# Convolution taps as 64-row tiles, a stride-2 layer by image pairs, and a reordered attention in a hybrid block on one Trainium2 core

## The chip, the core and the metric

The kernel runs on one core of a Trainium2 chip. TensorE (PE in the profile; its weight loads are PEld) multiplies matrices into PSUM, VectorE (DVE) and ScalarE (ACT) move and change data, GpSimd (POOL) does little here, and SyncE (SP) issues most of the transfers. The metric is the device time of one execution in microseconds (us), lower is better.

## What is computed

The input is a batch of 4 images of 32 channels and 16 x 16 pixels. The reference runs a channel attention block, a small convolution network with two stride-2 stages and two upsampling stages, then a token attention, a mixture of experts, a second token attention and a second mixture. Cut to the parts that the change touches:

```python
def basic_block(x, w1, w2, stride=1, ds=None):
    out = jax.nn.relu(conv3(x, w1, stride) * BN_S)
    out = conv3(out, w2, 1) * BN_S
    identity = conv1x1(x, ds, stride) * BN_S if ds is not None else x
    return jax.nn.relu(out + identity)
x = basic_block(x, e0b0c1, e0b0c2)
x = basic_block(x, e0b1c1, e0b1c2)
f0 = x
x = basic_block(x, e1b0c1, e1b0c2, stride=2, ds=e1b0ds)
x = basic_block(x, e1b1c1, e1b1c2)
...
scores = jnp.einsum('bqd,bkd->bqk', inputs, inputs)
weights = jax.nn.softmax(scores, axis=-1)
out = jnp.einsum('bqk,bkd->bqd', weights, inputs)
```

## The kernel before

All engines are programmed by hand: each has one list of instructions in the order of the code, and semaphores tie them together. Nothing is scheduled by a planner.

**The convolutions.** A map of 16 x 16 pixels is held with 4 groups of 32 partitions: group j holds the columns whose number is j modulo 4, with the 32 channels inside. A 3 x 3 convolution is then three taps (dy = 0, 1, 2), and for each tap one product per output group j: 128 partitions in, 32 rows out (`tap_rows`, L796), written to the PSUM partitions `rows(j)`. Four products with different output groups lie side by side in the array. Everything is fp32, and the trace shows each fp32 product as two passes (MATMUL records), each with its own weight load; so one layer of one image pair is 12 products and 24 passes.

An output group at the edge needs its neighbour's column one place to the left or right. So each wide map is stored twice: copy 0 in place, copy 1 shifted for half of the groups (`inner`, L228, and `moved`, L255). `window` (L767) picks the copy that an output group reads: groups 1 and 2 read copy 0, groups 0 and 3 read copy 1. After each layer the result is taken out of PSUM (an eviction) four times: VectorE writes the lower 64 partitions of both copies (L405 and L407, for the input map L397), ScalarE the upper 64 (L614 and L616, L606).

The layers of size 16 run as two units, one for each pair of images (`PAIRS`): e0b0c1, e0b0c2, e0b1c1, e0b1c2, each first for pair 0 and then for pair 1. In a second convolution of a block (a name that ends in c2) the unit begins with one product by `ident_bn` of 128 x 128, which adds the block's input (L791). The stride-2 layer e1b0c1 makes maps of size 8 and is one unit for all four images. It waits for the evictions of both pairs; it and the other layers that read a map of size 8 start with the groups that read copy 0, before copy 1 is written (L817 to L822). After each small layer TensorE multiplies constants (`keep_warm`), which has no use but to keep TensorE busy.

**The transfer for the residual.** When the channel attention is done (x1), SyncE issues 16 small transfers that rearrange it into `x1_cols` (L308). VectorE adds them to the output of e0b1c2 as `base` (L418, four instructions). In VectorE's list these stand between the eviction of e1b0c1 and that of e1b0c2, behind a wait for all 16 transfers (L415, semaphore `cols_in`).

**The token attentions.** `attention` on TensorE (L865) computes scores for 4 images, runs 2 warm-ups, and multiplies probabilities by values: image by image (b = 0 to 3), for each half of the queries (qh) two products that add up over the key halves (h). All products of an image write the same 32 PSUM partitions. ScalarE makes the probabilities: image 0 in two halves by h, images 1 and 2 whole, image 3 in two halves by qh, so a unit of `PARTS` = 6 signals. VectorE sums them (`den`, L470). The attention is used twice (39 to 43.5 us and 58 to 62.7 us). Before each transposition of a layer norm (`turn`, L858) stand warm-ups, 3, 6, 7 and 6 of them.

Of the kernel before, what the change touches and what calls it, by code (L numbers as in the profile page):

```python
# [72 lines left out]
LN_WARM_UPS = 3, 6, 7, 6  # L73
TOP_WARM_UPS, HOP_WARM_UPS, OUT_WARM_UPS, ATT_WARM_UPS, GATE_WARM_UPS, GATE_T_WARM_UPS = 5, 1, 1, 2, 5, 1
# [4 lines left out]
def build(nc, first, attn_vo, conv_w, gate_w, gate_b, w1, b1, w2, b2, router_w, router_b, expert_w, out):  # L79
    with ExitStack() as ctx:  # L80
# [126 lines left out]
        moved_dve, moved_act = sem("moved_dve"), sem("moved_act")  # L207
# [47 lines left out]
        def moved(name, size, sl, part):  # L255
            k = 0 if part == LOWER else 1
            return maps[name][part, 1, sl, 1:size + 1, k:k + size // J]

        def rows(b):
            return slice(C * b, C * b + C)  # L260

# [75 lines left out]
        def _(dve):  # L337
# [56 lines left out]
            for u, sl in enumerate(PAIRS):  # L394
                dve.wait_ge(gn_mm, u + 1)
                for to in (inner("gn", H, LOWER)[:, sl], moved("gn", H, sl, LOWER)):
                    last = dve.tensor_copy(to, columns(gn_bank[u][LOWER, 0:2 * S], sl, H))  # L397
# [68 lines left out]
            def attention(i, src, dst, ready):  # L466
                for b in range(B):
# [101 lines left out]
        def _(act):  # L569
# [33 lines left out]
            for u, sl in enumerate(PAIRS):  # L603
                act.wait_ge(gn_mm, u + 1)
                for to in (inner("gn", H, UPPER)[:, sl], moved("gn", H, sl, UPPER)):
                    last = act.activation(to, columns(gn_bank[u][UPPER, 0:2 * S], sl, H), ACT.Copy)  # L606
                last.then_inc(gn_act, 1)
            for i, (name, size, stride) in enumerate(CONVS):
                if not shifted(size // stride):
                    continue  # L610
                for u in range(len(units_of(size // stride))):
                    ps, sl, o, n = conv_out(i, u)
                    act.wait_ge(conv_mm, conv_done(name, u))
                    act.activation(inner(name, o, UPPER)[:, sl], columns(ps[UPPER, 0:n], sl, o), ACT.Relu, scale=BN  # L614
                                   ).then_inc(conv_act, 1)
                    act.activation(moved(name, o, sl, UPPER), columns(ps[UPPER, 0:n], sl, o), ACT.Relu, scale=BN  # L616
                                   ).then_inc(moved_act, 1)
# [70 lines left out]
        def _(pe):  # L688
# [88 lines left out]
            def conv(i, u):  # L777
# [10 lines left out]
                if name.endswith("c2"):  # L788
                    s_src, s_size, s_stride = CONVS[i - 2][0] if i > 1 else "gn", *CONVS[i - 1][1:]
                    if s_stride == 1:  # L790
# [74 lines left out]
            def attention(i, n):  # L865
# [188 lines left out]
```

## Time and profile before

| what | us |
|---|---|
| median of 3 runs (lowest, highest) | 77.17 (76.66, 77.72) |
| the profiled execution | 76.92 |
| its span from first to last instruction | 75.1 |
| left around the span | 1.8 |
| busy: PE, PEld, DVE, ACT | 64.2, 43.0, 40.3, 29.6 |

Where the span goes: transfers in, channel attention and group norm until 17.5 us; the size-16 layers until 25.5; the small layers and the upsampling until 36; first attention until 43.5; first mixture until 56; second attention until 62.7; second mixture and the output until 75.1.

How to read the rows further down. A timeline row gives start and length in us, engine, line, operation, output <- input, the tile of the array for PE (partitions in * rows out, so 128*32 is a tile of 32 output rows), the shape, and how many instructions are merged in the row. In brackets stands the idle time of the engine before it and what ended that. Passes overlap: a row of 24 passes that lasts 0.87 us holds six steps of four passes side by side. A row of stretches gives the length, then for PE, PEld, DVE, ACT and POOL the busy time with the number of instructions, then the granted TensorE clock (1.00 is 2.4 GHz), the share of the DMA engines and GB/s.

### The profile page before, as it was taken

How to read it: one execution, taken by the hardware profiler on the slowest of the kernel's cores; microseconds unless marked ns; L12 is line 12 of the kernel's file. 1: busy time of each engine (PE TensorE's matmuls, PEld its weight loads, DVE VectorE, ACT ScalarE, POOL GpSimd, SP SyncE). 2: the span in 40 equal slices, each digit the busy share in tenths (PEclk: the TensorE clock that was granted, in tenths of full speed). 3: DMA queues.
4: the chain of work that ended last, by engine and by line, in shares of the span. 5: the costliest groups of instructions: out<-in, count | busy, mean ns of one | idle time of the engine just before them, and what ended most of it. 6: DMA issues, size and time to landing. Idle time of an engine off the chain costs nothing.

```text
span 75.1 us, 2351 instructions
## 1 busy us (share of the span) xinstructions
PE 64.2 (85%) x952; PEld 43.0 (57%) x964; DVE 40.3 (54%) x170; ACT 29.6 (39%) x104; POOL 6.7 (9%) x24
## 2 busy tenths in 40 slices
PE   5999999968999788887859987979886998989970
PEld 2266755436687558565635853737552595465960
DVE  3014994735554462412643986562166198679950
ACT  3420997135443332100338525184714662425000
POOL 5991000000000000000000000000000000002400
PEclk9999999999999999999999999999999999999999
DMA  0999999400000000000000000000000000000011
GB/s 3 287 357 386 383 378 365 135 9 13 13 18 18 13 9 4 9 0 0 9 0 0 0 0 0 0 0 9 0 0 0 0 9 0 0 0 0 4 29 41
DMA packets 4382, 4.69 MB, mean 62 GB/s; under 512 B 1555, under 2 KB 3348, under 8 KB 4372
## 3 DMA queue, kind: packets, MB, share of 16 engines
q1 hardware_dynamic: 4082, 4.36, 17.2%
q10 hardware_dynamic: 290, 0.20, 0.9%
q8 instruction: 7, 0.11, 0.7%
q14 instruction: 3, 0.02, 0.1%
HBM read 4.29 MB, written 0.13 MB: 59 GB/s over the span
## 4 chain that ended last, share of the span: by engine, by line
PE 66%; DVE 14%; issue 6%; ACT 6%; DMA 4%; DVEq 0%; ACTq 0%
PE psum L690 59%; DMA first_s<-first_dram 4%; PE psum L706 3%; PE psum L862 2%; DVE rest L539 1%; ACT ln_log L622 1%; DVE best L526 1%; PE psum L891 1%; DVE ln_stats L445 1%; DVE nrm L453 1%; DVE n_t L458 1%; ACT prob L660 1%; ACT att_cols L649 1%; DVE t L517 1%; DVE att L382 1%
## 5 line engine op out<-in xcount | busy, mean ns | idle before, releaser
L690 PE MATMUL psum<-const-bfloat16-1.0 128*128 128x512 bf16 (+1 forms) x66 | 19.7, 401 | 1.3 <-PEq L1047 0.8
L690 PEld LDWEIGHTS psum<-const-bfloat16-1.0 128*128 128x128 bf16 x78 | 7.4, 105 | 8.3 <-issue 4.6
L470 DVE TENSOR_REDUCE den<-probs 128x2 f32<-128x512 f32 x8 | 4.9, 680 | 3.5 <-ACT probs L637 3.5
L622 ACT ACTIVATE ln_log<-ln_stats,eps 128x4 f32<-128x4 f32 x8 | 2.2, 299 | 10.9 <-DVE ln_stats L445 10.9
L326 POOL MEMSET best<- 128x48 f32 x1 | 0.1, 138 | 61.3 <-DVE best L526 61.3
L690 PEld LDWEIGHTS psum<-probs,nrm 128*32 128x32 f32 x64 | 4.4, 109 | 0.9 <-issue 0.9
L690 PE MATMUL psum<-probs,nrm 128*32 128x128 f32 x64 | 4.9, 275 | 0.0
L585 ACT ACTIVATE probs<-psum,negmax 128x256 f32<-128x256 f32 x8 | 3.7, 482 | 0.0
L690 PE MATMUL psum<-map_e0b1c,bd 128*32 128x128 f32 (+1 forms) x80 | 3.0, 269 | 0.7 <-DVE map_e0b1c L405 0.5
L690 PE MATMUL psum<-ident,weighed 128*128 128x128 f32 x24 | 3.1, 285 | 0.2 <-DVE weighed L551 0.2
L690 PE MATMUL psum<-map_e0b0c,bd 128*32 128x128 f32 x96 | 3.2, 274 | 0.0
L690 PEld LDWEIGHTS psum<-ident,weighed 128*128 128x128 f32 x24 | 2.9, 191 | 0.5 <-DVE weighed L551 0.4
L361 DVE TENSOR_REDUCE negmax<-psum 128x2 f32<-128x512 f32 x4 | 2.6, 683 | 1.0 <-PE psum L690 1.0
L690 PE MATMUL psum<-n_t 32*128 32x256 f32 x32 | 2.3, 398 | 0.9 <-DVE n_t L458 0.9
L706 PE MATMUL psum<-ident,probs 128*128 128x128 f32 x16 | 3.0, 286 | 0.1
L690 PEld LDWEIGHTS psum<-map_e0b0c,bd 128*32 128x32 f32 x96 | 2.5, 108 | 0.5 <-DVE map_e0b0c L405 0.2
L690 PEld LDWEIGHTS psum<-map_e0b1c,bd 128*32 128x32 f32 x80 | 2.0, 109 | 1.2 <-issue 1.0
L706 PEld LDWEIGHTS psum<-ident,probs 128*128 128x128 f32 x16 | 1.8, 140 | 1.3 <-ACT probs L585 0.9
L405 DVE TENSOR_SCALAR map_e0b0c<-psum 64x128 f32<-64x128 f32 x4 | 1.1, 282 | 2.4 <-PE psum L690 2.4
L356 DVE TENSOR_SCALAR q<-psum,first_s 128x128 f32<-128x128 f32 x2 | 0.6, 347 | 3.3 <-PE psum L690 3.3
L637 ACT ACTIVATE probs<-psum 128x256 f32<-128x256 f32 x4 | 1.5, 383 | 2.0 <-PE psum L690 1.9
L453 DVE TENSOR_TENSOR nrm<-ln_c,ln_rstd 128x128 f32<-128x128 f32 x8 | 2.0, 288 | 0.6
(185 smaller groups left out, 120.3 us busy)
## 6 DMA issues: line engine op xcount, KB each, us to landing
bd<-conv_w_dram SPq DMA_DIRECT2D x10, 192.0 KB, 4.0
bd<-conv_w_dram SPq DMA_DIRECT2D x4, 256.0 KB, 4.6
first_s<-first_dram SPq DMA_DIRECT2D x1, 258.0 KB, 3.3
w1s<-w_dram SPq DMA_DIRECT2D x1, 256.0 KB
w2s<-w_dram SPq DMA_DIRECT2D x1, 256.0 KB
expert_ws<-expert_w_dram SPq DMA_DIRECT2D x1, 256.0 KB
x_cols<-x SPq DMA_DIRECT2D x16, 8.0 KB, 1.8
attn_vos<-attn_vo_dram ACTq DMA_DIRECT2D x1, 128.0 KB, 3.5
```

The source lines that it names most:

```text
L361: dve.tensor_reduce(negmax[:, b], scores(b)[:].rearrange("p (h n) -> p h n", h=HALF), AX.X, ALU.max, negate=True).then_inc(max_ready, 1)
L382: dve.tensor_tensor(att[:, i], pv_bank[h][:, 0:128], rden[:, i], ALU.mult).then_inc(dve_step, 1)
L405: dve.tensor_scalar(inner(name, o, LOWER)[:, sl], columns(ps[LOWER, 0:n], sl, o), BN, 0.0, ALU.mult, ALU.max).then_inc(conv_dve, 1)
L445: dve.bn_stats(ln_stats[:, h, 2 * j:2 * j + 2].rearrange("p u s -> p (u s)"), src[h][:, 2 * j:2 * j + 2].rearrange("p u c -> p c u")).then ...
L453: dve.tensor_tensor(nrm[i][:, B * h:B * h + B, :], ln_c[:, h], spread(ln_rstd[:, h]), ALU.mult).then_inc(n_ready, 1)
L470: dve.tensor_reduce(den[:, :, b], probs[:, b], AX.X, ALU.add).then_inc(dve_step, 1)
L585: act.activation(probs[:, b, h, :], image_scores(b, h), ACT.Exp, bias=negmax[:, b, h:h + 1], accum_out=prob_sums[:, b, h:h + 1]).then_inc( ...
L622: act.activation(ln_log[:, h], ln_stats[:, h, :, 2], ACT.Ln, scale=1.0 / C, bias=eps[:, 0:1]).then_inc(act_step, 1)
L637: act.activation(probs[:, 0, h], token_scores(0, h), ACT.Exp, scale=scale).then_inc(att_probs, 1)
L690: return pe.matmul(o, w, r, start=start, stop=stop, skip_group_check=True)
L706: last = pe.transpose(to[:, width * j:width * j + 128], probs[:, b, h, 128 * j:128 * j + 128], ident[:])
L862: pe.transpose(turned_n[i][h][:, 128 * h:128 * h + 128], nrm[i][:, B * h:B * h + B, :].rearrange("p b c -> p (b c)"), ident[:]).then_inc(n ...
```

## The change

1. Maps of size 16 that are read with stride 1 (`gn`, e0b0c1, e0b0c2, e0b1c1: `two_sided`) are stored so that copy 0 serves the output groups 0 and 1 together and copy 1 the groups 2 and 3. A tap is then two products of 64 output rows, not four of 32, and the product by `ident_bn` becomes two of 64 rows.
2. For this the four groups lie at different offsets, and an eviction of such a map takes three instructions on VectorE (64, 32 and 32 partitions) and three on ScalarE (32, 32 and 64), not two and two.
3. The semaphores `moved_dve` and `moved_act` are gone: a layer waits for all of its input's eviction. The layers that read a map of size 8 no longer start early on copy 0.
4. The stride-2 layer e1b0c1 runs pair by pair: 12 products of 32 columns for pair 0, which need only pair 0's map, then 12 for pair 1 (before: 12 products of 64 columns for all images).
5. In the attention TensorE starts image 0 with its first key half and alternates images 2 and 3 at the end; VectorE sums image 0 in two halves. One of two warm-ups is dropped in each attention, and one of six before the last layer norm's transposition.

```diff
-LN_WARM_UPS = 3, 6, 7, 6
-TOP_WARM_UPS, HOP_WARM_UPS, OUT_WARM_UPS, ATT_WARM_UPS, GATE_WARM_UPS, GATE_T_WARM_UPS = 5, 1, 1, 2, 5, 1
+LN_WARM_UPS = 3, 6, 7, 5
+TOP_WARM_UPS, HOP_WARM_UPS, OUT_WARM_UPS, ATT_WARM_UPS, GATE_WARM_UPS, GATE_T_WARM_UPS = 5, 1, 1, 1, 5, 1
...
+        def two_sided(name):
+            return name in ("gn", "e0b0c1", "e0b0c2", "e0b1c1")
+
+        def places(name, size, sl, part):
+            def place(p, copy, k):
+                return p, maps[name][p, copy, sl, 1:size + 1, k:k + size // J]
+
+            if not two_sided(name):
+                return [place(part, 0, 0), place(part, 1, 0 if part == LOWER else 1)]
+            if part == LOWER:
+                return [place(part, 0, 0), place(rows(0), 1, 0), place(rows(1), 1, 1)]
+            return [place(rows(2), 0, 0), place(rows(3), 0, 1), place(part, 1, 1)]
...
-                        dve.tensor_scalar(inner(name, o, LOWER)[:, sl], columns(ps[LOWER, 0:n], sl, o), BN, 0.0, ALU.mult,
-                                          ALU.max).then_inc(conv_dve, 1)
-                        dve.tensor_scalar(moved(name, o, sl, LOWER), columns(ps[LOWER, 0:n], sl, o), BN, 0.0, ALU.mult,
-                                          ALU.max).then_inc(moved_dve, 1)
+                        for p, to in places(name, o, sl, LOWER):
+                            last = dve.tensor_scalar(to, columns(ps[p, 0:n], sl, o), BN, 0.0, ALU.mult, ALU.max)
+                        last.then_inc(conv_dve, 1)
...
+                    elif two_sided(s_src):
+                        for k, to in enumerate((LOWER, UPPER)):
+                            mm(ps[to, 0:n], ident_bn[:, to], maps[s_src][:, k, sl, 1:1 + size, k:k + size // J], stop=False)
...
-                        pe.wait_ge(conv_act, wide_done(src, v))
-                        tap_rows((1, 2) if stride == 1 else (1, 3), (0,))
-                        pe.wait_ge(moved_dve, wide_done(src, v))
-                        pe.wait_ge(moved_act, wide_done(src, v))
-                        tap_rows((0, 3) if stride == 1 else (0, 2), (0,))
-                        last = tap_rows(range(J), (1, 2))
+                if two_sided(src):
+                    for dy in range(3):
+                        for k, to in enumerate((LOWER, UPPER)):
+                            last = mm(ps[to, 0:n], bd[:, first + dy, to], maps[src][:, k, sl, dy:dy + size, k:k + size // J],
+                                      start=(dy == 0 and not name.endswith("c2")), stop=(dy == 2))
+                elif size == H and stride == 2:
+                    for v, pair in enumerate(PAIRS):
+                        pe.wait_ge(conv_dve, conv_done(src, v))
+                        pe.wait_ge(conv_act, wide_done(src, v))
+                        for dy in range(3):
+                            for j in range(J):
+                                last = mm(ps[rows(j), n // 2 * v:n // 2 * v + n // 2], bd[:, first + dy, rows(j)],
+                                          window(src, size, pair, dy, stride, j), start=(dy == 0), stop=(dy == 2))
...
-                for b in range(B - 1):
-                    pe.wait_ge(att_probs, PARTS * i + b + 2)
+                for h in range(HALF):
+                    pe.wait_ge(att_probs, PARTS * i + h + 1)
                     for qh in range(HALF):
-                        values(qh, b)
+                        values(qh, 0, (h,))
+                pe.wait_ge(att_probs, PARTS * i + 3)
                 for qh in range(HALF):
-                    pe.wait_ge(att_probs, PARTS * i + B + qh + 1)
-                    values(qh, B - 1).then_inc(att_pv, 1)
+                    values(qh, 1)
+                pe.wait_ge(att_probs, PARTS * i + 4)
+                values(0, 2)
+                pe.wait_ge(att_probs, PARTS * i + 5)
+                for h in range(HALF):
+                    values(1, 2, (h,))
+                    last = values(0, 3, (h,))
+                last.then_inc(att_pv, 1)
+                pe.wait_ge(att_probs, PARTS * i + 6)
+                values(1, 3).then_inc(att_pv, 1)
```

How the lists move, at three places. First TensorE's list from e0b0c2 (the first c2 layer) to the first unit of e0b1c1, before (the trace shows two passes for each product; `bd` are the tap weights, `map_gn` is the network's input):

```order
L690 MATMUL psum<-map_gn,ident_bn 128x128 [waits conv_in1]
L690 MATMUL psum<-map_e0b0c,bd 32x128 [waits moved_act,moved_dve,conv_dve]
L690 MATMUL psum<-map_e0b0c,bd 32x128 x11
L690 MATMUL psum<-map_gn,ident_bn 128x128
L690 MATMUL psum<-map_e0b0c,bd 32x128 [waits moved_act,moved_dve,conv_dve]
L690 MATMUL psum<-map_e0b0c,bd 32x128 x11
L690 MATMUL psum<-map_e0b0c,bd 32x128 [waits moved_dve,moved_act,conv_dve,conv_in2]
L690 MATMUL psum<-map_e0b0c,bd 32x128 x11
```

The same place after the change:

```order
L700 MATMUL psum<-map_gn,ident_bn 64x128 [waits conv_in1]
L700 MATMUL psum<-map_gn,ident_bn 64x128
L700 MATMUL psum<-map_e0b0c,bd 64x128 [waits conv_act,conv_dve]
L700 MATMUL psum<-map_e0b0c,bd 64x128 x5
L700 MATMUL psum<-map_gn,ident_bn 64x128 x2
L700 MATMUL psum<-map_e0b0c,bd 64x128 [waits conv_act,conv_dve]
L700 MATMUL psum<-map_e0b0c,bd 64x128 x5
L700 MATMUL psum<-map_e0b0c,bd 64x128 [waits conv_act,conv_dve,conv_in2]
L700 MATMUL psum<-map_e0b0c,bd 64x128 x5
```

A unit's 12 products of 32 rows are 6 of 64, and the product by the identity has the same tile shape as the taps beside it.

Second, TensorE's list at the stride-2 layer e1b0c1, before, up to the downsampling products of the next layer (`conv_in5`):

```order
L690 MATMUL psum<-map_e0b1c,bd 32x64 [waits conv_act,conv_dve,conv_in4]
L690 MATMUL psum<-map_e0b1c,bd 32x64
L690 MATMUL psum<-map_e0b1c,bd 32x64 [waits moved_act,moved_dve]
L690 MATMUL psum<-map_e0b1c,bd 32x64 x9
L690 MATMUL psum<-const-bfloat16-1.0 128x512
L690 MATMUL psum<-map_e0b1c,bd 32x64 [waits conv_in5]
```

After the change:

```order
L700 MATMUL psum<-map_e0b1c,bd 32x32 [waits conv_act,conv_dve,conv_in4]
L700 MATMUL psum<-map_e0b1c,bd 32x32 x11
L700 MATMUL psum<-map_e0b1c,bd 32x32 [waits conv_act,conv_dve]
L700 MATMUL psum<-map_e0b1c,bd 32x32 x11
L700 MATMUL psum<-const-bfloat16-1.0 128x512
L700 MATMUL psum<-map_e0b1c,bd 32x64 [waits conv_in5]
```

The first twelve now wait for pair 0 alone, the second twelve for pair 1.

Third, VectorE's list behind e1b0c1, which keeps its order (after the change; L418 before is L425 here, and the rows around it are the evictions of e1b0c1 and e1b0c2):

```order
L414 TENSOR_SCALAR map_e1b0c<-psum 64x4x8x2 [waits conv_mm]
L414 TENSOR_SCALAR map_e1b0c<-psum 64x4x8x2
L425 SCALAR_TENSOR_TENSOR base<-map_e0b1c,x_cols 128x64 [waits cols_in,conv_dve,conv_act]
L425 SCALAR_TENSOR_TENSOR base<-map_e0b1c,x_cols 128x64 x3
L414 TENSOR_SCALAR map_e1b0c<-psum 64x4x8x2 [waits conv_mm]
L414 TENSOR_SCALAR map_e1b0c<-psum 64x4x8x2
```

The wait for the 16 transfers still stands ahead of the eviction of e1b0c2.

## Rows read from the trace of the kernel before

**Rows 1.** The page: the chain that ended last, by engine.

```profile
PE 66%; DVE 14%; issue 6%; ACT 6%; DMA 4%; DVEq 0%; ACTq 0%
```

**Rows 2.** Stretches: the size-16 layers.

```profile
17.50:25.50 8.00, 7.89 (x200) 6.12 (x200) 3.55 (x16) 3.14 (x16) 0.00 (x0) 1.00 0.07 15
```

**Rows 3.** Timeline: e0b0c2 of pair 0 and the start of pair 1.

```profile
18.97 0.49 PE L690 MATMUL psum<-map_gn,ident_bn 128*128 128x128 f32 x2
19.39 0.87 PE L690 MATMUL psum<-map_e0b0c,bd 128*32 128x128 f32 x24
20.18 0.49 PE L690 MATMUL psum<-map_gn,ident_bn 128*128 128x128 f32 x2
20.32 0.28 DVE L405 TENSOR_SCALAR map_e0b0c<-psum 64x128 f32<-64x128 f32 x1 [0.74 <-PE psum L690]
```

**Rows 4.** Timeline: tiles of 32 and of 64 rows with 64 columns; a weight load.

```profile
16.21 0.65 PE L690 MATMUL psum<-x1n,ident 128*32 128x64 f32 x32 [0.57 <-DVE x1n L391]
35.83 1.15 PE L690 MATMUL psum<-ident,x 128*64 128x64 f32 x32
...
L690 PEld LDWEIGHTS psum<-ident,x 128*64 128x64 f32 x7 | 0.3, 136 | 0.4 <-DVE x L432 0.4
```

**Rows 5.** Timeline: the input map's evictions, e0b0c1, and a later start of a unit.

```profile
16.78 0.88 DVE L397 COPY map_gn<-psum 64x128 f32<-64x128 f32 x4 [0.62 <-PE psum L690]
17.52 1.52 PE L690 MATMUL psum<-map_gn,bd 128*32 128x128 f32 x48 [0.33 <-DVE map_gn L397]
21.74 0.27 DVE L407 TENSOR_SCALAR map_e0b0c<-psum 64x128 f32<-64x128 f32 x1
22.09 0.63 PEld L690 LDWEIGHTS psum<-map_e0b0c,bd 128*32 128x32 f32 x24 [0.23 <-DVE map_e0b0c L405]
```

**Rows 6.** Timeline: the last size-16 eviction, e1b0c1, and a layer of 16 columns.

```profile
25.48 0.28 DVE L405 TENSOR_SCALAR map_e0b1c<-psum 64x128 f32<-64x128 f32 x1 [0.73 <-PE psum L690]
25.89 0.88 PE L690 MATMUL psum<-map_e0b1c,bd 128*32 128x64 f32 x24 [0.48 <-DVE map_e0b1c L405]
26.84 0.22 DVE L405 TENSOR_SCALAR map_e1b0c<-psum 64x64 f32<-64x64 f32 x1 [0.88 <-PE psum L690]
...
32.10 0.38 PE L690 MATMUL psum<-map_e2b0c,bd 128*32 128x16 f32 x24
```

**Rows 7.** The transfers of L308, a DMA window (20 to 22.5), and VectorE behind them.

```profile
L308 SPq DMA_DIRECT2D x_cols<-x x16: 571/591/1529, 14.4 to 24.8; - x16
...
DMA to landing us min/median/max: 1.7/1.8/3.1
...
q8 instruction: 1, 0.02, 3.0%
...
27.11 0.61 DVE L418 SCALAR_TENSOR_TENSOR base<-map_e0b1c,x_cols 128x64 f32<-128x64 f32 x4
27.92 0.22 DVE L405 TENSOR_SCALAR map_e1b0c<-psum 64x64 f32<-64x64 f32 x1 [0.20 <-PE psum L690]
```

**Rows 8.** Timeline: the first token attention.

```profile
40.15 0.61 PE L690 MATMUL psum<-const-bfloat16-1.0 128*128 128x512 bf16 x2
40.48 0.59 ACT L640 ACTIVATE probs<-psum 128x512 f32<-128x512 f32 x1
40.69 2.47 DVE L470 TENSOR_REDUCE den<-probs 128x2 f32<-128x512 f32 x4 [1.77 <-ACT probs L637]
40.73 2.43 PE L690 MATMUL psum<-probs,nrm 128*32 128x128 f32 x32
41.43 0.68 ACT L644 ACTIVATE probs<-psum 128x256 f32<-128x256 f32 x2
43.20 0.28 ACT L649 ACTIVATE att_cols<-psum 128x128 f32<-128x128 f32 x1 [0.16 <-PE psum L690]
```

**Rows 9.** Timeline: the last layer norm's warm-ups and transposition.

```profile
64.64 1.00 PE L690 MATMUL psum<-const-bfloat16-1.0 128*128 128x320 bf16 x6
64.78 0.49 DVE L453 TENSOR_TENSOR nrm<-ln_c,ln_rstd 128x128 f32<-128x128 f32 x2
65.34 0.28 PEld L862 LDWEIGHTS psum<-ident,nrm 128*128 128x128 f32 x2
```

More of the change, by code:

```diff
@@ L395, in _ @@
                 dve.wait_ge(gn_mm, u + 1)
[L396 to L397 removed]
+                for p, to in places("gn", H, sl, LOWER):
+                    last = dve.tensor_copy(to, columns(gn_bank[u][p, 0:2 * S], sl, H))
                 last.then_inc(gn_dve, 1)
@@ L466, in attention @@
             def attention(i, src, dst, ready):
-                for b in range(B):
+                for h in range(HALF):
+                    dve.wait_ge(att_probs, PARTS * i + h + 1)
+                    steps[0] += 1
+                    dve.tensor_reduce(den[:, h, 0:1], probs[:, 0, h], AX.X, ALU.add).then_inc(dve_step, 1)
+                for b in range(1, B):
                     dve.wait_ge(att_probs, PARTS * i + (b + 2 if b < B - 1 else PARTS))
@@ L613, in _ @@
                     act.wait_ge(conv_mm, conv_done(name, u))
[L614 to L617, printed above, removed]
+                    for p, to in places(name, o, sl, UPPER):
+                        last = act.activation(to, columns(ps[p, 0:n], sl, o), ACT.Relu, scale=BN)
+                    last.then_inc(conv_act, 1)
             def layer_norm(i):
@@ L789, in conv @@
                     s_src, s_size, s_stride = CONVS[i - 2][0] if i > 1 else "gn", *CONVS[i - 1][1:]
-                    if s_stride == 1:
-                        mm(ps[:, 0:n], ident_bn[:], inner(s_src, s_size)[:, sl], stop=False)
-                    else:
+                    if s_stride == 2:
                         taps(bd[:, SLOT[name[:4] + "ds"][0], :],
                              lambda j: maps[s_src][:, 0, sl, 1:1 + s_size:2, j // 2:j // 2 + s_size // J - 1:2], start=True)
-                def tap_rows(groups, dys=range(3)):
-                    for dy in dys:
-                        for j in groups:
-                            last = mm(ps[rows(j), 0:n], bd[:, first + dy, rows(j)], window(src, size, sl, dy, stride, j),
-                                      start=(dy == 0 and not name.endswith("c2")), stop=(dy == 2))
-                    return last
+                    elif two_sided(s_src):
+                        for k, to in enumerate((LOWER, UPPER)):
+                            mm(ps[to, 0:n], ident_bn[:, to], maps[s_src][:, k, sl, 1:1 + size, k:k + size // J], stop=False)
+                    else:
+                        mm(ps[:, 0:n], ident_bn[:], inner(s_src, s_size)[:, sl], stop=False)
                 if i == 0:
@@ new lines, in conv @@
+                if two_sided(src):
[11 more added lines that the diff above has]
+                                          window(src, size, pair, dy, stride, j), start=(dy == 0), stop=(dy == 2))
+                else:
+                    for dy in range(3):
+                        last = taps(bd[:, first + dy, :], lambda j: window(src, size, sl, dy, stride, j),
+                                    start=(dy == 0 and not name.endswith("c2")), stop=(dy == 2))
@@ L865, in attention, with values @@
             def attention(i, n):
-                def values(qh, b):
-                    for h in range(HALF):
+                def values(qh, b, halves=range(HALF)):
+                    for h in halves:
                         last = mm(bank[2 + qh][rows(b), 0:128], nrm[n][:, B * h + b, :],
```

20 lines of the change are left out of this document (5 added, 15 removed).

## The prediction

> **What bounds the kernel now.** I read the page's chain of waits first: it is TensorE's for two thirds [rows 1]. Then the stretches, to see where: in the size-16 layers TensorE is busy 7.89 of 8.00 us at the full granted clock, VectorE and ScalarE not half of it [rows 2]. What is worth something there must take time from TensorE or from the hand-over between a layer and its evictions. Then the timeline of one unit, to see what TensorE does in it. In e0b0c2 the two passes of the identity start at 18.97, the taps at 19.39, the next unit's identity at 20.18 [rows 3]. So 24 tap passes take 0.79 us and two identity passes 0.42, a unit 1.21. Two units in a row without an identity, 48 passes, last 1.52 us [rows 5]; against 0.87 for 24 passes [rows 3] that is 0.65 for six more steps of four passes, 0.108 a step. At that pace taps and identity would be eight steps or 0.87. The other 0.34 lies where the tile shape changes from 128*32 to 128*128 and back: TensorE lets one shape run out before the other begins.
>
> **Tap rows of 64.** A c2 unit has identity and taps of the same shape now. If a step of two 64-row passes lasts as long as one of four 32-row passes, each of the four c2 units falls from 1.21 to 0.87 and a c1 unit stays at 0.65. No row shows 64-row tiles with 128 columns. The nearest show both shapes with 64 columns: 32 passes of 32 rows (eight steps) in 0.65 us, 32 passes of 64 rows (16 steps) in 1.15 [rows 4]. With the last pass's tail in it that is 0.081 and 0.072 a step, so I take 0.108 for both shapes. That would be 4 x 0.34 = 1.37 less, if TensorE alone set the pace.
>
> It will not, since the evictions grow. Four copies of the input map take 0.88 on VectorE, each 0.28 long and begun 0.20 after the one before [rows 5]. A third instruction adds 0.20: an eviction takes 0.69, not 0.49. I cost one of 32 partitions like one of 64, since it moves as many columns. The first unit then starts at 17.72, not 17.52. From there one image pair needs, for each layer, 0.93 from its first tap to the eviction (20.32 - 19.39) [rows 3], 0.69 for the eviction, and 0.08 until TensorE starts again (22.09 against an end at 22.01) [rows 5]: 1.70. TensorE's own work for both pairs is 1.30 in a c1 layer and 1.74 in a c2 layer. The two limits are nearly equal, so I follow the starts. Pair 0: 17.72, 19.42, 21.12, 22.86. Pair 1, behind pair 0 and its own evictions: 18.37, 20.29, 21.99, 23.73. The last eviction starts at 24.66, before at 25.48 [rows 6]: 0.8 earlier. Nearly all of this comes in the second half; in the first half the longer evictions eat what the identities give. Bounds: 1.2 earlier (TensorE alone, 1.37 less the 0.20 at the start) and 0.3 earlier (a second wait of 0.08 at each of the layers' eight starts).
>
> **The stride-2 layer by pairs.** Before, the eviction of e1b0c1 began 1.36 after that of e0b1c2 (26.84 - 25.48) [rows 6]. After, pair 0's 24 passes lie in the time in which pair 1 is evicted. Pair 1 needs 0.48 for its eviction (two instructions as before), 0.10 to start and 24 passes of 32 columns. 24 passes of 16 columns last 0.38, of 64 columns and stride 2 0.88 [rows 6]; I take 0.50, nearer to the first. With 0.07 from the last pass to the eviction this is 1.15, so it begins at 25.81 and not at 26.84: 1.03 earlier. Bounds 0.77 and 1.15 by the two rows.
>
> **What is late next: the 16 transfers.** Behind the eviction of e1b0c1 VectorE waits for them, then runs the four additions, and only then evicts e1b0c2. Before, they cost nothing: the additions began at 27.11, right behind the evictions, and VectorE was idle 0.20 before the next one at 27.92 [rows 7]. The transfers hang on x1, which the change does not touch. The last is issued at 24.8 and lands 1.8 later, at 26.6 [rows 7]. VectorE now reaches that wait at 25.81 + 0.27 = 26.08, so it stands until 26.7. With 0.61 for the additions the eviction of e1b0c2 starts at 27.3, not at 26.89 where TensorE would allow it. Of 1.03 us, 0.6 is left; ScalarE's half is early, but TensorE needs both. Bounds: 1.03 (they land before 26.08) and 0.1 (they land 0.5 later).
>
> **The early start that goes.** Four layers read a map of size 8, and began with two output groups on copy 0, then waited again for copy 1. Now they wait once for all. A loss is at most one eviction of 0.2 each, part of it under the additions: 0.6. A gain is possible, since the old passes stood still at the second wait with half of the array unused; I bound it at 0.2. I take 0.
>
> **The attentions.** The warm-ups start at 40.15 and the values at 40.73 [rows 8]; one fewer is 0.22 (0.61 for two, less 0.39 for one). The values of image 0 could start at 40.51. But image 1 needs its exponentials, which end at 41.07 (40.48 + 0.59) [rows 8], and with 0.1 to start that is 41.17, when image 1 started before as well: the 32 passes last 2.43, four images each about 0.47 after the last. So the head start is lost. What is left is the end, where the halves of images 2 and 3 run side by side. Following the passes of 0.108 from the exponentials' ends, the last ends 0.1 sooner. VectorE's four sums of 0.69 end 0.1 sooner too, since image 0 is summed as its halves come. I take 0.1 for each attention, 0 to 0.22, twice.
>
> **The last layer norm.** Six warm-ups take 1.00 and the transposition's weights load at 65.34, while the first half of `nrm` is there at about 65.07 (half of 0.49 and its length from 64.78) [rows 9]. One warm-up fewer is 0.14, all on the path; bounds 0 and 0.14.
>
> **Sum.** -0.6 (layers and transfers), 0 (early starts), -0.2 (attentions), -0.14 (layer norm): -0.94. The profiled execution took 76.92, its span 75.1 with 1.8 around it; 76.92 - 0.94 = 75.98. The median of the three runs is 77.17, 0.25 above, and by it the sum would be 76.2. I give 76.0.
>
> **A rival on the transfers.** One of the 16 issues took 1.53 us where the median is 0.59, so all behind it are 0.94 late; in the same window stands a packet of 0.02 MB of the queue that carries instructions, and no other large one [rows 7]. If after the change no such packet meets the transfers, the last lands at about 25.7, VectorE does not wait, and 1.03 is kept: 76.92 - 1.37 = 75.5. For it: the change halves TensorE's instructions in this stretch, which moves what is fetched when. Against it: the issues go on until 25.4, so a packet two microseconds later still meets the rest.
>
> The Trainium skill ("Runtime: NRT & Kernel Launch", Instruction fetch mechanics) says that an engine's instructions are fetched in blocks of 16 KiB, 256 instructions, on a DMA queue, and that this is mostly hidden. The trace agrees with the size, not with "hidden" for a neighbour: 0.94 us here. By that rule the block would come after the same count of passes and loads, of which the stretch holds 400 in 8.0 us before [rows 2] and some 224 in 7.0 after, so at about 22.7 and not 20.7: later, but still within the issues. By "hidden" it would be the 75.5 of this rival.
>
> **A rival on the evictions.** VectorE's 0.69 for a unit is more than TensorE's 0.65 for a c1 unit. If the third instruction costs more than its 0.20 (a start that waits twice, or a copy of 32 partitions that lasts longer), 0.1 more for each of the eight units takes 0.8, and e1b0c1 and the transfers then hide nothing: the layers give 0.2 to 0.3, and the time is 76.5. For it: the limits are so near each other. Against it: VectorE and ScalarE are busy for less than half of that stretch [rows 2].
>
> **Slower.** The step of two 64-row passes may not be 0.108. A load of 64 weight columns lasts 0.136 [rows 4]. If a step cannot be shorter than a load, the 56 steps of the size-16 layers (four c1 units of six, four c2 units of eight) cost 56 x 0.028 = 1.57 more: 76.92 - 1.37 + 1.57 = 77.1. If two 64-row tiles do not overlap at all, 56 x 0.108 = 6.0 more: 81.6. It turns slower from a step of 0.132 on (1.37 / 56 = 0.024 more). Against it stand the 64-column rows, whose steps of 0.072 are shorter than their own loads [rows 4]. (A lower granted clock where warm-ups go would be slower too; but the values follow at once, and I give it no share.)
>
> **Chances.** The forecast (the transfers set the end of the layers) 0.60, itself 75.5 to 76.5; no wait for transfers 0.17; the evictions take the gain 0.18; slower tiles 0.05. A measurement of this kernel tells about 2% from no change, 1.5 us; 2% below the median is 75.6. Faster by more: half of the transfers' rival and some 0.1 of the forecast's own spread, 0.20. Slower by more than 2% is only the far end of the tiles' rival with some noise, 0.04. The rest, 0.76, is within. The range takes the transfers' rival and the evictions' in, with the spread of the runs (76.7 to 77.7): 75.1 to 77.0.
>
> **What would show it.** In the changed profile: the identity's passes of 64 rows stand 0.22 before the taps, with no 0.4; steps of 0.108; VectorE's three evictions 0.69; the last size-16 eviction at about 24.7; VectorE idle before the additions and released by the transfers at about 26.7; the e1b0c2 eviction at 27.3; image 1's values still started by its exponentials; the last transposition free of warm-ups. The prediction is wrong if the additions begin right behind the evictions before 26.4 (then 75.5), if the last size-16 eviction is no earlier than 25.2 (76.5 or more), or if steps are longer than 0.13 (slower).

## The result and the profile after

The changed kernel took 78.45 us, the median of three runs (77.99 to 78.47), against 77.17 for the kernel before: a ratio of 1.016, with a 95% interval from 1.010 to 1.022. The forecast was 76.0, within 75.1 to 77.0. It is wrong in its sign: the change was measured 1.3 us slower. Of a kernel's executions, those over 1.5% above its fastest are left out of every ratio and interval here, on both sides, while medians and ranges are of all.

The page of the profiled execution shows a span some 1.5 us longer, and in the chain of waits TensorE's share down and "issue" up, against [rows 1]:

```profile
span 76.7 us, 2230 instructions
PE 61%; DVE 15%; issue 8%; ACT 8%; DMA 4%; DVEq 0%; ACTq 0%
```

"Issue" is time for which the profile shows no releaser. The timeline of TensorE shows where the time went (start, length, instruction; in brackets the idle time before it and what ended it):

```profile
4.01 2.08 PE L700 MATMUL psum<-first_s 128*128 128x256 f32 x6
5.88 0.98 PE L700 MATMUL psum<-const-bfloat16-1.0 128*128 128x512 bf16 x2
17.27 0.65 PE L700 MATMUL psum<-x1n,ident 128*32 128x64 f32 x32 [0.57 <-DVE x1n L399]
...
33.28 0.29 PE L700 MATMUL psum<-map_e2b0c,ident_bn 128*128 128x16 f32 x2 [0.16 <-issue]
33.51 0.23 PE L700 MATMUL psum<-map_e2b1c,bd 128*32 128x16 f32 x2
34.94 0.38 PE L700 MATMUL psum<-map_e2b1c,bd 128*32 128x16 f32 x22 [1.20 <-issue]
35.25 0.39 PE L700 MATMUL psum<-const-bfloat16-1.0 128*128 128x512 bf16 x1
```

Two things stand there that the forecast has no term for. First, the matmuls of x1n begin at 17.27, before at 16.21 [rows 4]: 1.06 us late, in code that the change leaves alone. The six first_s matmuls and the passes behind them last about twice as long until 6.5 us as in the execution below (2.08 for 1.14). Second, in e2b1c2 TensorE runs two of 24 tap passes, stands still for 1.20 us, and runs the other 22. Their operands had been there since the first pass; the layer ends 1.43 us late (34.94 + 0.38 against 33.51 + 0.38).

A second measurement of the same kernel (after_again, below) caught an execution of 75.41 us, whose timeline has neither:

```profile
3.80 1.14 PE L700 MATMUL psum<-first_s 128*128 128x256 f32 x6
4.78 0.60 PE L700 MATMUL psum<-const-bfloat16-1.0 128*128 128x512 bf16 x2
15.78 0.65 PE L700 MATMUL psum<-x1n,ident 128*32 128x64 f32 x32 [0.58 <-DVE x1n L399]
16.35 1.58 DVE L405 COPY map_gn<-psum 64x128 f32<-64x128 f32 x6 [0.62 <-PE psum L700]
17.38 1.54 PE L700 MATMUL psum<-map_gn,bd 128*64 128x128 f32 x24 [0.62 <-ACT map_gn L617]
18.29 1.56 ACT L626 ACTIVATE map_e0b0c<-psum 32x128 f32<-32x128 f32 x6 [0.39 <-PE psum L700]
18.29 1.58 DVE L414 TENSOR_SCALAR map_e0b0c<-psum 64x128 f32<-64x128 f32 x6 [0.36 <-PE psum L700]
19.95 0.41 PE L700 MATMUL psum<-map_gn,ident_bn 128*64 128x128 f32 x4
20.17 1.88 PE L700 MATMUL psum<-map_e0b0c,bd 128*64 128x128 f32 x24
24.86 0.48 DVE L414 TENSOR_SCALAR map_e0b1c<-psum 64x128 f32<-64x128 f32 x2 [0.40 <-PE psum L700]
25.96 0.35 DVE L414 TENSOR_SCALAR map_e1b0c<-psum 64x64 f32<-64x64 f32 x2 [0.62 <-PE psum L700]
26.23 0.69 DVE L425 SCALAR_TENSOR_TENSOR base<-map_e0b1c,x_cols 128x64 f32<-128x64 f32 x4
27.07 0.35 DVE L414 TENSOR_SCALAR map_e1b0c<-psum 64x64 f32<-64x64 f32 x2
27.55 0.56 PE L700 MATMUL psum<-map_e1b0c,bd 128*32 128x64 f32 x24 [0.23 <-DVE map_e1b0c L414]
32.00 0.38 PE L700 MATMUL psum<-map_e2b1c,bd 128*32 128x16 f32 x24
34.85 1.15 PE L700 MATMUL psum<-ident,x 128*64 128x64 f32 x32 [0.15 <-DVE x L439]
63.40 0.49 DVE L460 TENSOR_TENSOR nrm<-ln_c,ln_rstd 128x128 f32<-128x128 f32 x2
63.83 0.28 PEld L874 LDWEIGHTS psum<-ident,nrm 128*128 128x128 f32 x2
```

To take the late start out, I count every moment from the x1n matmuls of its own execution (16.21 before, 15.78 here). What is left is the change, without the standstill:

| moment | before | after | difference | predicted |
|---|---|---|---|---|
| first taps | 1.31 [rows 5] | 1.60 | +0.29 | +0.20 |
| last size-16 eviction | 9.27 [rows 6] | 9.08 | -0.19 | -0.8 |
| eviction of e1b0c1 | 10.63 [rows 6] | 10.18 | -0.45 | -1.03 |
| eviction of e1b0c2 | 11.71 [rows 7] | 11.29 | -0.42 | -0.6 |
| tokens of x2 | 19.62 [rows 4] | 19.07 | -0.55 | -0.6 |
| last layer norm's nrm | 48.57 [rows 9] | 47.62 | -0.95 | -0.8 |
| its transposition | 49.13 [rows 9] | 48.05 | -1.08 | -0.94 |

The first execution, counted likewise, ends 0.48 later than before instead of 1.08 earlier: 1.43 for the standstill and 0.12 in the first attention. With the 1.06 by which it starts late that is the longer span.

### The profile page after: what moved, and what is told of

The parts are those of the page before. It is cut to its first block, busy times and chain, and to the rows that moved or that the text cites. A ratio compares the mean times of both kernels' runs of the same rounds, so it can differ in the third digit from the quotient of the medians.

```text
span 76.7 us, 2230 instructions
## 1 busy us (share of the span) xinstructions
PE 63.9 (83%) x885; PEld 43.3 (56%) x897; DVE 43.0 (56%) x180; ACT 32.5 (42%) x112; POOL 6.7 (9%) x24
## 4 chain that ended last, share of the span: by engine, by line
PE 61%; DVE 15%; issue 8%; ACT 8%; DMA 4%; DVEq 0%; ACTq 0%
PE psum L700 54%; DMA first_s<-first_dram 4%; PE psum L716 3%; PE psum L874 2%; PE psum L912 2%; DVE rest L550 1%; ACT ln_log L632 1%; ACT map_e0b0c L626 1%; ACT map_gn L617 1%; DVE base L425 1%; DVE best L537 1%; DVE ln_stats L452 1%; DVE n_t L465 1%; DVE nrm L460 1%; ACT prob L670 1%
## 5 line engine op out<-in xcount | busy, mean ns | idle before, releaser
L481 DVE TENSOR_REDUCE den<-probs 128x2 f32<-128x512 f32 x6 | 3.7, 680 | 0.1
L700 PE MATMUL psum<-map_e0b0c,bd 128*64 128x128 f32 x48 | 3.5, 275 | 0.3
L414 DVE TENSOR_SCALAR map_e0b0c<-psum 32x128 f32<-32x128 f32 (+1 forms) x12 | 3.0, 279 | 0.9 <-PE psum L700 0.7
L626 ACT ACTIVATE map_e0b0c<-psum 32x128 f32<-32x128 f32 (+1 forms) x12 | 3.1, 270 | 0.8 <-PE psum L700 0.7
L700 PE MATMUL psum<-map_e0b1c,bd 128*32 128x32 f32 (+2 forms) x80 | 3.0, 239 | 0.5 <-issue 0.3
L700 PEld LDWEIGHTS psum<-map_e0b0c,bd 128*64 128x64 f32 x48 | 2.7, 135 | 0.9 <-DVE map_e0b0c L414 0.6
L477 DVE TENSOR_REDUCE den<-probs 128x1 f32<-128x256 f32 x4 | 1.6, 420 | 2.7 <-ACT probs L647 2.7
L414 DVE TENSOR_SCALAR map_e0b1c<-psum 64x128 f32<-64x128 f32 (+1 forms) x10 | 2.5, 278 | 1.0 <-PE psum L700 0.9
L626 ACT ACTIVATE map_e0b1c<-psum 64x128 f32<-64x128 f32 (+1 forms) x10 | 2.5, 270 | 0.9 <-PE psum L700 0.8
```

The lines of the kernel that those rows point to most:

```text
L414: last = dve.tensor_scalar(to, columns(ps[p, 0:n], sl, o), BN, 0.0, ALU.mult, ALU.max)
L477: dve.tensor_reduce(den[:, h, 0:1], probs[:, 0, h], AX.X, ALU.add).then_inc(dve_step, 1)
L481: dve.tensor_reduce(den[:, :, b], probs[:, b], AX.X, ALU.add).then_inc(dve_step, 1)
L626: last = act.activation(to, columns(ps[p, 0:n], sl, o), ACT.Relu, scale=BN)
L700: return pe.matmul(o, w, r, start=start, stop=stop, skip_group_check=True)
```

## The experiments

Each kernel gives one profile and 6 or 12 timed executions; ratios are to the kernel before. It is measured beside them and took 76.4 to 78.2, median 76.9 to 77.5.

**1. What recurs, which part costs.** after_again is the changed kernel itself.

> The changed kernel once more. Theory 1 (the 1.20 us in which TensorE stood still in the middle of e2b1c2's taps is the fetch of its next block of instructions, and belongs to the place of the instruction in the list): it stands again after the second tap of e2b1c2, 1 to 1.4 us long, and the time is 77.4 to 78.5. Theory 2 (it was an event of one execution): it is gone or elsewhere, and the time is about 1.2 less than the first measurement, 77.2. In the start (before 9 us, code that the change leaves alone) TensorE's passes went to full speed at 6.5 us in the first profile of this kernel and at 4.4 in the profile of before, which is 1.06 us of the difference: if that differs from execution to execution, this profile can show another moment.

Measured: 75.41, 75.88, 76.05 and 77.79, 77.99, 78.38, a lower and an upper group with nothing between. Neither theory as I put it: the standstill comes and goes with the execution. Over the lower group alone the ratio is 0.985 (0.978 to 0.991). A third measurement (after_third) gave 75.44, then 77.42 to 78.09 five times; its profile is of the upper group and has the standstill, with the x1n matmuls at 16.02, so early. The late start is therefore not what it needs.

no_rows64 undoes the tap rows:

```
 def two_sided(name):
-    return name in ("gn", "e0b0c1", "e0b0c2", "e0b1c1")
+    return False
```

> The change without the tap rows of 64: four rows of 32, identity of 128 and two eviction instructions as before, but the stride-2 layer by pairs, the attentions and the layer norm as after. Theory 1: TensorE has as many instructions ahead of e2b1c2 as before, so it does not stand still there; time 76.3 to 76.9 (0.27 from the pairs, less what the transfers take, 0.2 and 0.14 from the rest). Theory 3 (the pairs or the attentions are what costs): the time stays near the changed kernel's, 77.5 to 78.5.

Measured: 77.79 median (76.49 to 80.45 over 12), ratio 1.001 (0.996 to 1.007). Its profile has no standstill in e2b1c2, as theory 1 wants, but the time was not 76.3 to 76.9. There is a standstill a little further on, in the products behind e2b1c2's output (the expectation overlooked that the pairs add 12 products, so the list is not as long as before). TensorE's timeline:

```profile
34.52 0.32 PE L700 MATMUL psum<-map_e2b1c,bd 128*32 128x16 f32 x16
35.18 0.32 PE L700 MATMUL psum<-map_e2b1c,bd 128*32 128x16 f32 x16 [0.35 <-issue]
```

And e1b0c1 is evicted 0.26 earlier from the x1n matmuls, but then VectorE waits for the transfers. VectorE's timeline:

```profile
26.85 0.35 DVE L414 TENSOR_SCALAR map_e1b0c<-psum 64x64 f32<-64x64 f32 x2 [0.63 <-PE psum L700]
28.31 0.63 DVE L425 SCALAR_TENSOR_TENSOR base<-map_e0b1c,x_cols 128x64 f32<-128x64 f32 x4 [1.11 <-ACT map_e1b0c L626]
```

The releaser named there had long been done. The DMA view from 25.0 to 28.3 us has the packets of a queue, and the transfers issued with their time to landing:

```profile
q8 instruction: 1, 0.02, 1.8%
...
x_cols<-x SPq DMA_DIRECT2D x1, 8.0 KB, 3.2
```

The last transfer landed 3.2 us after its issue, with a packet of the instruction queue in the same window. The prediction gave it the median's 1.8, though the slowest of the 16 had taken 3.1 before [rows 7]. This is the wait that the prediction put after the change.

act_order changes the order of ScalarE's three instructions:

```
-    return [place(rows(2), 0, 0), place(rows(3), 0, 1), place(part, 1, 1)]
+    return [place(rows(3), 0, 1), place(rows(2), 0, 0), place(part, 1, 1)]
```

> The changed kernel with ScalarE's three instructions of an eviction in another order: image 3's 32 partitions, image 2's 32, then both. Theory of the evictions (two instructions follow each other at 0.18 when they begin at the same partition and at 0.28 when not): ScalarE's eviction goes from 0.28 + 0.28 + 0.25 = 0.82 to 0.28 + 0.18 + 0.26 = 0.72, VectorE's 0.77 then ends last, and the last size-16 eviction begins 0.2 to 0.4 earlier against the x1n passes. If the third instruction as such is what costs, the eviction stays at 0.82 and nothing moves. The standstill in e2b1c2 stays by theory 1, and the time is 0.2 to 0.4 under the changed kernel's.

Measured: 75.20, 75.29, 75.58, 76.54 and 77.95, 80.32; ratio over the lower group 0.979 (0.973 to 0.985). The last size-16 eviction begins 8.72 after the x1n matmuls, not 9.08: 0.36 earlier, as expected. The profiled execution is the one of 80.32; it has the wait for the transfers (0.88) and a standstill at the same second tap (0.92).

att_only is the kernel before with the attentions and the last layer norm of the changed one.

> The kernel before with the attentions and the last layer norm of the changed one, nothing else. By the prediction 0.34 less than before: 76.8 against 77.17. If the order of the values or the summing by halves costs: 0 to 0.5 more. By theory 1 nothing stands still in e2b1c2, since the list up to there is that of before.

Measured: 77.13 median (12), ratio 1.001 (0.997 to 1.006). Its profile has 0.22 and 0.21 less in the two attentions and 0.13 in the layer norm, and from the x1n matmuls it ends some 0.3 earlier than before. The timing does not show that: its interval leaves room for 0.2, less than the 0.34 expected. Why, stays open; each kernel's times are spread over 1 to 1.5 us.

**2. Does the standstill hang on the count of instructions, or on lateness?** Tiny passes in a wait of TensorE add instructions at almost no time:

```
 keep_warm(X1N_WARM_UPS)
+for j in range(5):          # 24, 48 or 133 in the others
+    mm(bank[7][rows(j % J), 0:16], warm[:, rows(j % J)], warm[:, 0:16])
```

> The changed kernel with 10 more instructions of TensorE (five loads, five passes of 16 columns) in its wait for the normalized x1, at no time. Ten profiles and runs of the changed kernel fall in two groups, 75.4 to 76.1 and 77.8 to 78.5; a profile of the first has no standstill in e2b1c2, one of the second has. If the standstill belongs to a count of instructions, it now stands 10 records earlier in the program, ahead of the taps of e2b1c2 (at its identity), and is about as long. Times: two groups again.

> The same 10 instructions as five more warm-ups (1.07 us), and VectorE normalizes x1 four times over, which makes the size-16 layers begin some 1.4 us later. In the first profile these layers began 1.5 us later than in the second one, and only the first had the standstill. If lateness brings it on (the block of instructions is asked for at a moment that is bad), every run has it: 78 to 79.5, all in one group. If not, two groups 1.4 above those of the changed kernel, 76.8 and 79.2.

> The changed kernel with 48 more instructions of TensorE in the same wait, 24 passes of 16 columns, at no or little time (up to 0.1). The end of the block moves 48 instructions ahead, to the last taps of e2b0c1 or the first of e2b0c2. By the count of instructions a standstill, if there is one, stands there; the block is then asked for in the taps of e1b0c1, 0.8 us earlier, and needed 0.7 earlier: 1.1 us long as before, two groups of times. If it is bound to a place of the program (e2b1c2) it stays there.

> The same with 96 instructions: the end of the block at the start of e2b0c1's taps, right behind the wait for e1b1c2's eviction. By the count of instructions a standstill hides for up to 0.4 us in that wait, and the time of the slower group falls by as much; the block before is entered in the base's or e0b1c2's time, when the 16 transfers go, and if it is asked for there the transfers may be late (up to 0.9 at e1b0c2).

Measured: pad_10 75.51, 76.01 and 77.83 to 79.51 four times: two groups. Its profile is of the lower one, so it doesn't tell whether the standstill moved. late_10 77.38 to 77.72 six times and 78.42 to 80.11 six times: two groups again, so lateness alone does not bring the slower one. pad_48: 12 executions from 75.84 to 77.69, median 76.56, ratio 0.994 (0.989 to 0.998). pad_96: six from 75.81 to 76.48, median 76.15, ratio 0.988 (0.982 to 0.994). Both profiles are free of the standstill, though both begin late (16.95 and 16.91). I had expected the slower group in pad_48, and it is not there.

**3. Count or place?** pad_256 puts 133 passes in place of five warm-ups; before_96 and no_pairs_96 have the 48 passes of pad_96; best_96 is pad_96 with ScalarE's better order.

> The changed kernel with 256 more instructions of TensorE: 133 small passes in place of five warm-ups ahead of the normalized x1, at about the same time (up to 0.5 more). If the standstill hangs on where the block of 256 instructions ends in the program, this one is back at the place of the changed kernel, the second tap of e2b1c2, and the times fall in two groups again, about 75.5 to 77.0 and 77.8 to 79. If more instructions as such keep it away (as the one group of 96 and of 48 could also mean), there is one group, and no time over 77.8.

> The kernel before with the same 96 instructions. If they help only because they move the end of a block away from e2b1c2, before, which has no standstill, gains nothing: 77.0 to 77.6 median. If they help by themselves (a busier TensorE ahead of the layers), it gains what the changed kernel did against its own median, up to 0.8: 76.5.

> The changed kernel with 96 instructions, but the stride-2 layer once for all images, behind the last eviction. By the step of the pairs (1.36 before against 1.11 after from the last size-16 eviction to e1b0c1's) it is 0.25 slower than the changed kernel with 96: 76.4 median against 76.15, the gap in the profile 1.36. If the transfers take back what the pairs give, it is equal.

> The changed kernel with 96 instructions and ScalarE's evictions in the order that saves one change of the first partition. The last size-16 eviction at 8.72 us from the x1n passes against 9.08 (as in the profile of that order alone), so 0.3 to 0.36 less than with 96 instructions alone where the transfers do not take it: 75.8 median, one group, against before 0.98. If the transfers bind (0.9 late in two of six profiles so far, where the second block of instructions met them), part of the runs stays at 76.2 to 76.7.

Measured: pad_256 76.01 to 76.86 five times and 77.69 to 79.91 seven times: the slower group is back, so more instructions as such don't keep it away. That the standstill made it is not shown here: six of the seven have a mean granted clock of 0.977 or 0.978, and the profile, one of them, is slow for other reasons. VectorE waits for the transfers (timeline),

```profile
28.00 0.85 DVE L425 SCALAR_TENSOR_TENSOR base<-map_e0b1c,x_cols 128x64 f32<-128x64 f32 x4 [1.39 <-DMA x_cols<-x]
```

TensorE waits with it, 1.58 us until 29.20, and behind that the granted clock is at the lower of its two levels, 1.2 GHz (stretches; the third number from the right):

```profile
31.00:33.50 2.50, 2.49 (x59) 1.17 (x58) 0.76 (x5) 0.30 (x2) 0.00 (x0) 0.50 0.02 7
```

before_96: 77.41 median, ratio 1.002 (0.997 to 1.008): the passes do nothing for the kernel before. no_pairs_96: 75.99 median of six, no slower than pad_96 in time; in the profile e1b0c1 is evicted 1.37 after the last size-16 eviction, in the changed kernel 1.10 (25.96 - 24.86). Six executions spread over a microsecond don't tell 0.27. best_96: 75.96 median (75.16 to 76.45), one group, ratio 0.984 (0.977 to 0.991): faster than the kernel before, and as fast as the lower group of the changed one. The last size-16 eviction begins 8.72 after the x1n matmuls, as expected. ScalarE's six instructions take 1.45 there, 1.56 above:

```profile
19.21 1.45 ACT L626 ACTIVATE map_e0b0c<-psum 32x128 f32<-32x128 f32 x6 [0.50 <-PE psum L700]
```

**4. Standstill or transfers?** The early passes move every block: the one that meets the transfers and the one that ends in e2b1c2. mid_48 adds 24 passes behind e1b0c2's warm-up instead; early_96_mid_160 has 48 passes early and 80 there.

> The changed kernel with 48 instructions (24 passes of 16 columns) behind e1b0c2's warm-up, in TensorE's wait there. The second block of instructions ends where it ended in the changed kernel, so it meets the last of the 16 transfers as often; the block that ended at the second tap of e2b1c2 now ends in e2b0c2's first taps. If the meeting with the transfers makes the slower group, two groups as in the changed kernel, 75.4 to 77 and 77.8 to 78.6. If the standstill makes it and the new place is better, one group, as with 48 early ones.

> 96 instructions early and 160 behind e1b0c2's warm-up (0.4 to 0.6 us longer than the wait there). The second block is asked for before the last transfers, as with 96 alone; the end of the later block is back at the second tap of e2b1c2. If the meeting with the transfers makes the slower group: one group, 76.2 to 77.1. If the standstill: two groups, 76.2 to 77.1 and about 1.2 above.

> The changed kernel once more, beside the two others. Two groups, 75.4 to 76.1 and 77.8 to 78.5; six of nine executions so far lay in the slower one. A profile of the slower group shows the wait for the transfers before e1b0c2, or the standstill in e2b1c2, or both; one of the faster group neither.

Measured: mid_48 75.46 to 77.67 over six, median 75.98, ratio 0.987 (0.982 to 0.992): no second group that can be told apart in six, although the block that could meet the transfers is where it was. after_third, beside it, has five of six at 77.42 to 78.09. early_96_mid_160: 77.63 to 78.19 and 79.74 to 80.14, three each, ratio 1.014 (1.008 to 1.021). Two groups, but both above the range expected. The profile is of the lower one (77.97), so the standstill is not what parts the two here (two of the upper three have a mean granted clock of 0.976 and 0.978). It stands still twice, in the middle of e1b0c2's 24 passes behind the added ones and again at the second tap of e2b1c2. TensorE's timeline:

```profile
28.43 0.43 PE L700 MATMUL psum<-map_e1b0c,bd 128*32 128x64 f32 x12
29.29 0.42 PE L700 MATMUL psum<-map_e1b0c,bd 128*32 128x64 f32 x12 [0.44 <-issue]
...
33.58 0.23 PE L700 MATMUL psum<-map_e2b1c,bd 128*32 128x16 f32 x2
34.46 0.37 PE L700 MATMUL psum<-map_e2b1c,bd 128*32 128x16 f32 x22 [0.65 <-issue]
```

The same in after_third, at the same tap, with no wait for the transfers ahead of it:

```profile
32.26 0.24 PE L700 MATMUL psum<-map_e2b1c,bd 128*32 128x16 f32 x2
33.42 0.38 PE L700 MATMUL psum<-map_e2b1c,bd 128*32 128x16 f32 x22 [0.92 <-issue]
```

In that execution the granted clock fell as well, long after, between the two attentions, for part of the stretch below to the lower level, 1.2 GHz; TensorE had been busy for 2.46 us of the three from 49 and 3.50 of the next four. The part from the second layer norm's nrm to the third's transposition took 1.3 us more than in the one of 75.41 (58.85 - 46.00 against 56.02 - 44.47). Stretches:

```profile
56.00:60.00 4.00, 3.52 (x14) 1.54 (x16) 2.02 (x11) 1.07 (x5) 0.00 (x0) 0.65 0.00 0
```

## Why the prediction was wrong

**The step that failed** is the one on the fetch of instructions. The prediction has these packets only as a danger for the 16 transfers ("If after the change no such packet meets the transfers ..."), and gives TensorE's own wait for them no term and no rival, though it had the block's size. What the runs showed in its place: the change shortens TensorE's list ahead of the small layers, and a block then ends behind the second tap of e2b1c2, after a stretch of small layers that uses up instructions quickly. Often the next block isn't there yet.

The DMA view shows the packet itself. For the first profile of the changed kernel, from 29.0 to 32.1 us, and then from 32.1 to 34.94:

```profile
DMA packets 0, 0.00 MB, mean 0 GB/s; under 512 B 0, under 2 KB 0, under 8 KB 0
...
DMA packets 1, 0.02 MB, mean 6 GB/s; under 512 B 0, under 2 KB 0, under 8 KB 0
...
q8 instruction: 1, 0.02, 3.0%
```

e1b0c2's taps begin at 29.02, the packet at about 32.2, and TensorE goes on at 34.94. In the execution of 75.41 us the taps begin at 27.55, the packet stands between 28.5 and 30.0, and the taps of e2b1c2 run in one piece from 32.00:

```profile
DMA packets 1, 0.02 MB, mean 11 GB/s; under 512 B 0, under 2 KB 0, under 8 KB 0
...
q8 instruction: 1, 0.02, 3.8%
```

That the standstill waits for this packet is shown by time and by count. The first packet takes 3.0% of 16 engines over 2.84 us, 1.36 us, so it ends at about 33.5, and TensorE goes on 1.4 later. Six standstills stand in five profiles (the first, after_third, act_order, no_rows64 and two in early_96_mid_160), and in each this distance is 1.2 to 1.5. In the execution of 75.41 the packet (0.91 long) ends 2.5 us ahead of the taps.

Four of the profiles show it at the same second tap, early_96_mid_160 with 256 instructions more; the profiles with 48 or 96 more don't show it there (no_pairs_96 has 0.24 us of it in e2b0c2, 0.62 for 24 passes that take 0.38 elsewhere). The count is in the stretches: from ahead of the x1n matmuls to the end of the standstill in the first profile and in no_rows64, and between the two standstills of early_96_mid_160.

```profile
17.00:34.93 17.93, 14.00 (x362) 11.32 (x366) 9.91 (x45) 8.51 (x36) 0.00 (x0) 1.00 0.05 10
16.30:35.17 18.87, 15.33 (x489) 11.78 (x494) 7.58 (x38) 5.62 (x28) 0.00 (x0) 1.00 0.05 10
29.29:34.45 5.16, 3.62 (x124) 2.86 (x126) 1.32 (x8) 0.67 (x4) 0.00 (x0) 1.00 0.01 3
```

Passes and weight loads are 728, 983 and 250: no_rows64 stands still 255 later in the list, and the two standstills of one kernel are 250 apart, without the few semaphore instructions between them (256 and 253 with those that the trace records).

In the kernel before, the same count from the x1n matmuls, 983, is reached in the first products of z (967 passes and loads lie ahead of them):

```profile
34.60 0.77 PE L690 MATMUL psum<-z,bd 128*32 128x64 f32 x32 [0.51 <-DVE z L427]
```

By the count a block ends there too, but TensorE waits for VectorE at that place anyway, and no standstill shows.

The Trainium skill ("Runtime: NRT & Kernel Launch", Instruction fetch mechanics) gives a block as 16 KiB, 256 instructions, and calls the cost of crossing into the next mostly hidden. The size agrees, by these counts. "Hidden" does not: 0.35 to 1.20 us of idle TensorE in these six. What stays open is why the packet starts 1 us after e1b0c2's taps in one execution and 3 in another; late_10 speaks against lateness, and the transfers are over by then.

How much of the slower group is the standstill is not settled to the last. mid_48 moves the end of this block and of those behind it, not of those ahead, and in its six executions no slower group shows; both profiles of the changed kernel's upper group have the standstill, the one of its lower group has not. But single executions add the late start (1.06), the transfers (0.88 to 1.39 where a packet meets them) or a lower clock (1.3). No execution of pad_48, pad_96, mid_48, no_pairs_96 or best_96, 36 in all, took over 77.7, and four took 77.42 or more; of the changed kernel's 15 it was ten and eleven.

**The other steps**, by the table above:

- Tap rows of 64: right. 24 passes of two units last 1.54, as 48 did [rows 5], and the taps follow the identity by 0.22 (20.17 - 19.95).
- The evictions were mis-sized: six instructions take 1.58 on VectorE and 1.56 on ScalarE, so one eviction some 0.8, not 0.69. I took 0.20 between instructions from four of the same partitions. The groups fit 0.18 to 0.21 where two begin at the same partition and 0.27 to 0.31 where not, and act_order, which saves one such change, gave 0.36 over the layers. The rival on the evictions was right here: -0.19 instead of -0.8.
- The stride-2 layer by pairs: right, 1.10 between the two evictions (predicted 1.15); without pairs 1.37.
- The transfers: predicted to take 0.4, took nothing in the changed kernel's three profiles. The layers ahead gained less and reached them later, and the 16 issues took 9.5 us from first to last, not 10.4 [rows 7], so the rival on the transfers had this part right. In no_rows64, act_order and pad_256 they did bind. The two errors largely cancel: -0.42 at e1b0c2 for -0.6.
- The early start of the small layers: no loss, as taken (-0.42 becomes -0.55 by the tokens of x2).
- The attentions: 0.2 each (-0.55 to -0.95 over both), the far end of the bounds, for 0.1. The layer norm: 0.13, predicted 0.14.

So the terms that the sum has come to -1.08 where it has -0.94, with the evictions wrong in one direction and the transfers and attentions in the other. That the lower group (75.41 to 76.05) lies where the forecast does is in part luck. The sum lacked a term, and that term decides the sign in most executions.

## What to carry to other kernels

A change that shortens an engine's list of instructions also moves where each block of it ends; look at which stretch uses up a block fastest, and whether the end of a block falls into it. If a kernel's times form two groups, look in both profiles for idle time that "issue" ended in the middle of a run of equal instructions; a few dozen tiny instructions placed in a wait moved it here, at no measurable cost. Count moments from a point behind which the change begins, since the start alone differed by 1.5 us between executions of the same code.

## What was not expected of the hardware

- Consecutive evictions on VectorE or ScalarE follow each other faster when they begin at the same partition (0.18 to 0.21 us from start to start, for 0.27 to 0.31); the order of three alone was worth 0.36 us in the layers.
- Up to some moment between 4.0 and 6.5 us, different in each execution, TensorE's passes last up to twice as long as behind it (the six of first_s 2.08 in one, 1.14 in another). The trace records no granted clock before 6.66 us in the one and 3.62 in the other, so the 1.00 that stretches give for that time is no reading, and whether it was the lower level is not shown. This moves all that follows by up to 1.5 us (x1n matmuls at 15.78 and 17.27 in two executions of one kernel).
- Where a packet of instructions stood in the same window as the last of the 16 transfers (no_rows64, act_order), that transfer landed 3.2 us after its issue; the median of the 16 is 1.8.
